# Sums of sixteen weighed products in a tree-routed feed-forward layer, with the places of a column laid side by side

## The chip, the cores and the metric

The kernel runs on the eight cores of one Trainium2 chip. Each core takes one row of the batch and no data passes between the cores. The metric is the device time of the slowest core in microseconds, and lower is better.

## The reference, cut to what matters

A convolution, two recurrent layers and a projection come first; they take the first two thirds of the time and the change doesn't touch them. The last layer is a tree of nodes of depth 7. Every token walks down eight nodes, and its output is the sum over these nodes of the node's matrix product, weighed with a gelu of the node's score:

```python
for _ in range(DEPTH + 1):
    all_nodes.append(current)
    score = jnp.einsum('td,td->t', flat_x, w1s[current]) + b1s[current]
    ...
    current = current * 2 + choice + 1
path_weights = jax.nn.gelu(jnp.abs(logits), approximate=False)
for i in range(DEPTH + 1):
    t_i = jnp.einsum('td,tdo->to', flat_x, w2s[nodes_i]) + b2s[nodes_i]
    out = out + t_i * path_weights[:, i][:, None]
```

## The kernel before, in words

In the last layer the tokens of a core are sorted by the third-level node that they reach into nine slot tiles of 128 tokens (SLOT_TILES, i = 0 to 8). For each tile TensorE computes 16 candidate products of 64 channels (PLACES = 16, CH = 64) into a pair of PSUM banks, p_y[i % 2], place after place: word 64·s + c holds channel c of place s. Each place has a coefficient per token (coef), which is zero or a weight of the path. The weighed products go to SBUF (weighed, two buffers in the space called early), and are summed over the 16 places:

- For the tiles of POOL_SUMS (0 to 5 and 7) VectorE multiplies (weigh, L898) and GpSimd adds. GpSimd halves the 16 places to 8 (L514), and in three more steps to 4, 2 and 1 (L519, outputs of 256, 128 and 64 words), adds the bias (L522), and makes the high and the low float16 half of the result (L523 and L524). These seven instructions are a turn of GpSimd below. Each waits for the one before it.
- For tiles 6 and 8 (DVE_SUMS) VectorE does all of it in weigh_and_sum: it multiplies (L938), sums the 16 places with a tensor_reduce (L941), adds the bias (L946), and makes the halves (L952 or L949 and L950, then L953). Tile 8 is done in two steps of 8 places, so that the first runs while TensorE is at the second bank.

The order on each engine is the order of the code, and semaphores tie the engines together. weigh(i) waits for TensorE's products of tile i (s_y), and for GpSimd having read the buffer, that is for L514 of tile i-2 (s_halved). TensorE's products(i) wait until the banks of tile i-2 are read: for weigh(i-2) (s_weighed), or, for tile 8, for the halves of tile 6 (s_ys_last). Between the weighings, VectorE makes the masked inputs for TensorE's next products (mask_x, L888, in the order of MASK_ORDER) and the matrices that bring sorted tokens back (bring_back, L870). TensorE brings back each tile's result (unsort), and at the very end VectorE adds the residual (L977) and the output is stored.

The buffers before are weighed[p, buffer, place, channel] and summed[p, place, channel].

Of the kernel before, what the change touches and what calls it, by code (L numbers as in the profile page):

```python
# [16 lines left out]
ALU = mybir.AluOpType  # L17
# [3 lines left out]
P = 128  # L21
CORES, SIN, CH, K = 8, 750, 64, 16
# [48 lines left out]
EARLY = 6144  # L71
# [13 lines left out]
PLACES = 16  # L85
BANK_PLACES = PLACES // 2
# [75 lines left out]
def tower(nc, phases, taps, x, biases, weights, w2_top, w2, b2, out):  # L162
    with ExitStack() as ctx:
        def sb(name, shape, dt=F32):
            return ctx.enter_context(nc.sbuf_tensor(name, shape, dt))

        def sem(name):
            return ctx.enter_context(nc.semaphore(name))
# [3 lines left out]
        early = sb("early", [P, EARLY])  # L172
# [36 lines left out]
        def bias(name):  # L209
# [66 lines left out]
        total = sb("total", [P, 2, CH])  # L276
        y_bias = x_words[:, SLOT_TILES * PATH:SLOT_TILES * (PATH + CH)].rearrange("p (i c) -> p i c", c=CH)
# [10 lines left out]

        x_mask = w2_f[:, :, :].rearrange("p q c -> p (q c)").bitcast(F16)[:, 0:2 * COPIES * 2 * CSLOTS].rearrange(
            "p (b k a n) -> p b k a n", b=2, k=COPIES, a=2)  # L290
        weighed = early[:, EARLY - 2 * PLACES * CH:].rearrange("p (b s c) -> p b s c", b=2, s=PLACES)
        assert TILES * SLOTS // 2 <= EARLY - 2 * PLACES * CH
        summed = sb("summed", [P, BANK_PLACES, CH])
        ys = sb("ys", [P, SLOT_TILES, 2, CH], F16)
        y_out = xn

# [18 lines left out]
        p_y = [pairs01, pairs23]  # L315
# [33 lines left out]
        s_y, s_weighed, s_halved, s_gates, s_gT, s_gTc, s_b2, s_b2c, s_to_token, s_ys = [sem(n) for n in (  # L349
            "y_done weighed_ready weighed_used gates_ready gates_transposed gatesT_ready biases_done "  # L350
            "biases_ready to_token_ready ys_ready").split()]
# [54 lines left out]
        def _(pool):  # L406
            done, step = [0], [0]
# [6 lines left out]
            def link(ins):  # L414
                step[0] += 1
                ins.then_inc(s_plink, 1)
                pool.wait_ge(s_plink, step[0])
# [63 lines left out]
            for i in range(SLOT_TILES):  # L481
                last = pool.memset(four_to[:, i:i + 1], float(GROUPS ** i))
# [22 lines left out]
            for m in range(1, SUB_LEVELS):  # L505
                a, n = TOP + 2 ** m - 1, 2 ** m
                last = pool.tensor_tensor(gates[:, :, a:a + n], mask[:, :, n:2 * n],
                                          pw[:, :, TOP + m:TOP + m + 1].broadcast_to([P, SLOT_TILES, n]), ALU.mult)
            last.then_inc(s_gates, 1)

            for j, i in enumerate(POOL_SUMS):
                pool.wait_ge(s_weighed, j + 1)
                half = BANK_PLACES
                pool.tensor_tensor(summed[:, :, :], weighed[:, i % 2, 0:half, :], weighed[:, i % 2, half:, :],  # L514
                                   ALU.add).then_inc(s_halved, 1)
                pool.wait_ge(s_halved, j + 1)
                while half > 1:
                    half //= 2
                    link(pool.tensor_tensor(summed[:, 0:half, :], summed[:, 0:half, :], summed[:, half:2 * half, :],  # L519
                                            ALU.add))  # L520
                pool.wait_ge(s_b2c, i // CHUNK + 1)
                link(pool.tensor_tensor(summed[:, 0, :], summed[:, 0, :], y_bias[:, i, :], ALU.add))  # L522
                link(pool.tensor_copy(ys[:, i, 0, :], summed[:, 0, :]))  # L523
                pool.tensor_tensor(ys[:, i, 1, :], summed[:, 0, :], ys[:, i, 0, :], ALU.subtract).then_inc(s_ys, 1)  # L524
                pool.wait_ge(s_ys, j + 1)

        @block.vector
        def _(dve):
            v = nc.vector
            chain = [0]  # L530

            def link(ins):
                chain[0] += 1
                ins.then_inc(s_link, 1)
                dve.wait_ge(s_link, chain[0])
# [357 lines left out]
            def weigh(i):  # L893

                dve.wait_ge(s_y, POOL_SUMS.index(i) + 1)
                if i >= 2:
                    dve.wait_ge(s_halved, POOL_SUMS.index(i - 2) + 1)
                v.tensor_tensor(weighed[:, i % 2, :, :], p_y[i % 2][:, :].rearrange("p (s c) -> p s c", c=CH),  # L898
                                coef[:, i, :].unsqueeze(2).broadcast_to([P, PLACES, CH]),
                                ALU.mult).then_inc(s_weighed, 1)  # L900

# [5 lines left out]
            for m in range(1, SUB_LEVELS):  # L907
# [3 lines left out]
                last = v.tensor_reduce(plog[:, :, TOP + m:TOP + m + 1], picked[:, :, n - 1:2 * n - 1], AX.X, ALU.add)  # L911
# [10 lines left out]
            for m, groups in ((2, 2), (4, 4)):  # L922
                at = PLACE0[m]
                last = v.tensor_tensor(
                    coef[:, :, at:at + 2 * groups].rearrange("p i (l g) -> p i l g", l=2),
                    mask[:, :, groups:2 * groups].unsqueeze(2).broadcast_to([P, SLOT_TILES, 2, groups]),
                    pw[:, :, TOP + m:TOP + m + 2].unsqueeze(3).broadcast_to([P, SLOT_TILES, 2, groups]), ALU.mult)
            link(last)
            def weigh_and_sum(i):

                steps = 2 if i == SLOT_TILES - 1 else 1
                n = PLACES // steps
                for step in range(steps):
                    here = slice(step * n, (step + 1) * n)
                    dve.wait_ge(s_y_last, 2 * DVE_SUMS.index(i) + (step + 1) * 2 // steps)
                    if i - 2 in POOL_SUMS and step == 0:
                        dve.wait_ge(s_halved, POOL_SUMS.index(i - 2) + 1)
                    link(v.tensor_tensor(weighed[:, i % 2, here, :],  # L938
                                         p_y[i % 2][:, step * n * CH:(step + 1) * n * CH].rearrange("p (s c) -> p s c", c=CH),
                                         coef[:, i, here].unsqueeze(2).broadcast_to([P, n, CH]), ALU.mult))  # L940
                    last = v.tensor_reduce(total[:, step, :], weighed[:, i % 2, here, :].rearrange("p s c -> p c s"),  # L941
                                           AX.X, ALU.add)
                    if step == 0:
                        link(last)
                        dve.wait_ge(s_b2c, i // CHUNK + 1)
                        last = v.tensor_tensor(total[:, 0, :], total[:, 0, :], y_bias[:, i, :], ALU.add)  # L946
                    link(last)
                if steps == 2:
                    v.tensor_tensor(ys[:, i, 0, :], total[:, 0, :], total[:, 1, :], ALU.add)  # L949
                    link(v.tensor_tensor(total[:, 0, :], total[:, 0, :], total[:, 1, :], ALU.add))  # L950
                else:
                    link(v.tensor_copy(ys[:, i, 0, :], total[:, 0, :]))  # L952
                v.tensor_tensor(ys[:, i, 1, :], total[:, 0, :], ys[:, i, 0, :], ALU.subtract).then_inc(s_ys_last, 1)  # L953
                dve.wait_ge(s_ys_last, DVE_SUMS.index(i) + 1)


            for c, order in enumerate(MASK_ORDER):
                tile, pair = c * CHUNK, 0 if c else MASKS_EARLY
                for step in order:
                    if step == "w":  # L960
                        weigh(tile)
                        tile += 1
                    else:
                        mask_x(c + 1, pair)
                        pair += 1
                if c == 0:
                    for i in range(BACK_EARLY, SLOT_TILES):
                        bring_back(i)
            for i in range((CHUNKS - 1) * CHUNK, SLOT_TILES):
                if i in POOL_SUMS:  # L970
                    weigh(i)
                else:
                    weigh_and_sum(i)
# [560 lines left out]
```

## Time and profile before

| | |
|---|---|
| median of 3 runs | 144.01 us (143.03 to 146.22) |
| profiled execution | 143.04 us |
| its span, slowest core | 141.3 us (138.6 to 141.3 over the cores) |
| TensorE busy | 113.4 us, 80% |
| VectorE busy | 104.2 us, 74% |
| ScalarE busy | 58.5 us, 41% |
| GpSimd busy | 56.0 us, 40% |

The busy shares are averages over stages that have different limits. The change lies in the last 41 us of the span, where the sums are made; there GpSimd is busy from 101.7 us to 135.6 us almost without a gap. What lies around the span (1.7 us of the profiled execution) is not on any engine.

### The profile page before, as it was taken

What the parts mean: (1) busy time and instruction counts of PE and PEld (TensorE: products, weight loads), DVE (VectorE), ACT (ScalarE), POOL (GpSimd) and SP (SyncE); (2) the same over time, 40 slices, a digit from 0 to 9 for tenths busy, and PEclk for the clock granted to TensorE, in tenths of its full rate; (3) what the DMA queues carried; (4) which work ended last, traced back from release to release, by engine and by line L of the source; (5) the groups of instructions that cost most, each with busy time, mean ns of one, the idle gap of its engine ahead of it and who ended that gap; (6) DMA issues with size and microseconds to landing.
All of it is one profiled execution on the core that took longest, in us unless ns stands there. A gap on an engine that the chain in (4) does not pass through costs nothing.

```text
span 141.3 us, 5507 instructions; the slowest of 8 cores (138.6 to 141.3 us)
## 1 busy us (share of the span) xinstructions
PE 113.4 (80%) x2234; PEld 93.4 (66%) x2234; DVE 104.2 (74%) x278; ACT 58.5 (41%) x186; POOL 56.0 (40%) x121
## 2 busy tenths in 40 slices
PE   5939129999999999887877993987999999961971
PEld 5829118998999988886433461364888799850771
DVE  3791388946877777488858969998799995379761
ACT  3442504775666655555225281934365351000000
POOL 7235089970000000021110000300998898888830
PEclk9999955999999999999999999758999999999599
DMA  5868144555444530000000000000000000000001
GB/s 75 254 147 189 18 112 144 153 141 155 137 120 107 140 115 5 5 5 0 7 0 7 0 5 0 2 0 0 5 0 0 5 0 5 0 0 0 5 0 56
DMA packets 3777, 7.48 MB, mean 53 GB/s; under 512 B 1511, under 2 KB 1960, under 8 KB 3752
## 3 DMA queue, kind: packets, MB, share of 16 engines
q1 hardware_dynamic: 3752, 7.12, 18.9%
q8 instruction: 19, 0.31, 1.0%
q14 instruction: 6, 0.05, 0.1%
HBM read 6.92 MB, written 0.20 MB: 50 GB/s over the span
## 4 chain that ended last, share of the span: by engine, by line
PE 45%; DVE 20%; POOL 13%; ACT 5%; SPq 5%; issue 5%; DMA 4%; DVEq 0%; ACTq 0%; POOLq 0%
PE pairs L1108 40%; POOL summed L519 5%; DMA early<-weights_dram 4%; POOL summed L514 4%; PE bank L1108 4%; SPq L377 3%; DVE early L870 2%; DVE total L941 2%; POOL summed L522 2%; DVE h_lo L607 2%; DVE early L938 1%; ACT h_hi L1008 1%; POOL ys L523 1%; DVE xp L707 1%; ACT w_hi L991 1%
## 5 line engine op out<-in xcount | busy, mean ns | idle before, releaser
L1108 PE MATMUL pairs<-h_hi,w_hi 128*128 128x49 f16 x492 | 34.7, 186 | 0.0
L1108 PE MATMUL pairs<-w_p,w_f 128*128 x270 | 29.2, 265 | 0.6 <-DVE w_f L888 0.6
L1008 ACT ACTIVATE h_hi<-pairs 128x98 f16<-128x98 f32 x82 | 19.9, 256 | 18.8 <-PE pairs L1108 17.9
L1108 PEld LDWEIGHTS pairs<-h_hi,w_hi 128*128 128x128 f16 x492 | 25.9, 98 | 1.3 <-issue 0.6
L1108 PEld LDWEIGHTS pairs<-w_p,w_f 128*128 128x128 f16 x270 | 23.4, 104 | 4.9 <-issue 1.3
L1108 PE MATMUL pairs<-h_hi,w_lo 128*128 128x49 f16 x324 | 25.9, 183 | 0.4 <-issue 0.4
L1108 PE MATMUL pairs<-h_lo,w_hi 128*128 128x49 f16 x324 | 23.8, 184 | 1.2 <-DVE h_lo L607 0.6
L607 DVE TENSOR_TENSOR h_lo<-h_f,h_hi 128x98 f16<-128x98 f32 x52 | 13.5, 262 | 10.0 <-ACT h_f L1010 9.6
L1108 PEld LDWEIGHTS pairs<-h_lo,w_hi 128*128 128x128 f16 x324 | 17.8, 96 | 2.4 <-DVE h_lo L607 1.2
L1108 PEld LDWEIGHTS pairs<-h_hi,w_lo 128*128 128x128 f16 x324 | 18.6, 96 | 0.8 <-issue 0.8
L490 POOL TENSOR_TENSOR rs<-rs,mhalf 128x2 f32<-128x2 f32 (+1 forms) x4 | 2.7, 674 | 37.5 <-DVE rs L698 37.5
L888 DVE TENSOR_TENSOR w_f<-xs,keep 128x1536 f16<-128x1536 f16 x15 | 16.0, 1095 | 0.7 <-ACT keep L1066 0.7
L1066 ACT ACTIVATE keep<-pairs 128x768 f16<-128x768 f32 x15 | 11.9, 806 | 7.6 <-PE pairs L1108 7.0
L1108 PE MATMUL pairs<-ones_k,bias_k 128*128 128x49 f16 x82 | 13.6, 186 | 1.1 <-DVE h_lo L607 0.8
L519 POOL TENSOR_TENSOR summed<-summed 128x256 f32<-128x256 f32 (+2 forms) x21 | 13.6, 649 | 1.6
L1010 ACT ACTIVATE h_f<-pairs 128x98 f32<-128x98 f32 x52 | 12.9, 248 | 0.0
L633 DVE SCALAR_TENSOR_TENSOR w_p<-w_f,w_p 128x256 f16<-128x256 f32 (+4 forms) x25 | 12.1, 483 | 0.6 <-ACT w_p L1047 0.4
L898 DVE TENSOR_TENSOR early<-pairs,coef 128x1024 f32<-128x1024 f32 x7 | 8.5, 1221 | 3.2 <-POOL summed L514 1.9
L1108 PE MATMUL pairs<-x1s,w_hi 128*128 128x49 f16 x82 | 10.0, 188 | 0.6 <-ACT x1s L999 0.6
L1108 PE MATMUL pairs<-x1b,w_lo 66*128 66x49 f16 x82 | 9.9, 187 | 0.0
L1108 PE MATMUL pairs<-bitsT,sel 128*128 128x384 f16 x30 | 8.4, 375 | 1.5 <-ACT keep L1066 1.2
L514 POOL TENSOR_TENSOR summed<-early 128x512 f32<-128x512 f32 x7 | 8.8, 1264 | 0.5
(210 smaller groups left out, 237.2 us busy)
## 6 DMA issues: line engine op xcount, KB each, us to landing
w_f<-w_dram SPq DMA_DIRECT2D x4, 512.0 KB, 3.9
w_f<-w_dram SPq DMA_DIRECT2D x4, 480.0 KB, 3.9
early<-taps_dram SPq DMA_DIRECT2D x1, 512.0 KB, 4.7
early<-weights_dram SPq DMA_DIRECT2D x1, 512.0 KB, 6.2
early<-x_dram SPq DMA_DIRECT2D x1, 414.0 KB, 5.8
early<-weights_dram SPq DMA_DIRECT2D x1, 384.0 KB, 7.5
w2t_f<-w_top_dram SPq DMA_DIRECT2D x2, 192.0 KB, 3.9
early<-x_dram SPq DMA_DIRECT2D x1, 311.0 KB, 6.3
```

The lines of the kernel that those rows point to most:

```text
L377: sp.dma_start(w_f32[:, part], weights[:, part]).then_inc(s_wload[i], 16)
L514: pool.tensor_tensor(summed[:, :, :], weighed[:, i % 2, 0:half, :], weighed[:, i % 2, half:, :], ALU.add).then_inc(s_halved, 1)
L519: link(pool.tensor_tensor(summed[:, 0:half, :], summed[:, 0:half, :], summed[:, half:2 * half, :], ALU.add))
L522: link(pool.tensor_tensor(summed[:, 0, :], summed[:, 0, :], y_bias[:, i, :], ALU.add))
L607: return v.tensor_tensor(h_lo[l][:, :, to:to + SEG], full, h_hi[l][:, :, to:to + SEG], ALU.subtract)
L633: return v.scalar_tensor_tensor(parts[:, :, 1, :], full, WSCALE, parts[:, :, 0, :], ALU.mult, ALU.subtract)
L888: v.tensor_tensor(x_mask[:, c % 2, 2 * q:2 * q + 2, :, :], xs[:, :, c * CSLOTS:(c + 1) * CSLOTS].unsqueeze(1).broadcast_to([P, 2, 2, CSLOTS]),
L898: v.tensor_tensor(weighed[:, i % 2, :, :], p_y[i % 2][:, :].rearrange("p (s c) -> p s c", c=CH), coef[:, i, :].unsqueeze(2).broadcast_to([ ...
L1008: a.activation(h_hi[l][:, :, to:to + SEG], z, ACT.Tanh, scale=1 / WSCALE).then_inc(hi_ready, 1)
L1010: a.activation(full, z, ACT.Tanh, scale=1 / WSCALE).then_inc(full_ready, 1)
L1066: a.activation(keep[:, n % KEEPS, :, :], p_bits[bits_bank(n)[0]][:, :, 0:CSLOTS], ACT.Copy).then_inc(s_keep, 1)
L1108: return mm(z, w, x, start=start, stop=True, skip_group_check=True)
```

## The change

The weighed products are stored with the 16 places of a channel as neighbours, weighed[p, buffer, channel, place], and the partial sums likewise, summed[p, channel, place]. VectorE's multiplications read PSUM in the same order as before and so write each word 64 bytes (16 words) behind the last; L898 and L938 do that. The reduction L941 reads neighbouring words, where it read words 256 bytes apart. GpSimd's additions read runs of 8, 4 and 2 neighbours in place of one long run, and write likewise; from the last addition on, single words 32 bytes apart are read and written (the last L519, and L522), and L523 and L524 read them. The numbers of words, the instructions and their order on each engine are the same.

```diff
-        weighed = early[...].rearrange("p (b s c) -> p b s c", b=2, s=PLACES)
+        weighed = early[...].rearrange("p (b c s) -> p b c s", b=2, s=PLACES)
-        summed = sb("summed", [P, BANK_PLACES, CH])
+        summed = sb("summed", [P, CH, BANK_PLACES])
...
# GpSimd
-                pool.tensor_tensor(summed[:, :, :], weighed[:, i % 2, 0:half, :], weighed[:, i % 2, half:, :],
+                pool.tensor_tensor(summed[:, :, :], weighed[:, i % 2, :, 0:half], weighed[:, i % 2, :, half:],
                                    ALU.add).then_inc(s_halved, 1)
...
-                    link(pool.tensor_tensor(summed[:, 0:half, :], summed[:, 0:half, :], summed[:, half:2 * half, :],
+                    link(pool.tensor_tensor(summed[:, :, 0:half], summed[:, :, 0:half], summed[:, :, half:2 * half],
                                             ALU.add))
                 pool.wait_ge(s_b2c, i // CHUNK + 1)
-                link(pool.tensor_tensor(summed[:, 0, :], summed[:, 0, :], y_bias[:, i, :], ALU.add))
-                link(pool.tensor_copy(ys[:, i, 0, :], summed[:, 0, :]))
-                pool.tensor_tensor(ys[:, i, 1, :], summed[:, 0, :], ys[:, i, 0, :], ALU.subtract).then_inc(s_ys, 1)
+                link(pool.tensor_tensor(summed[:, :, 0], summed[:, :, 0], y_bias[:, i, :], ALU.add))
+                link(pool.tensor_copy(ys[:, i, 0, :], summed[:, :, 0]))
+                pool.tensor_tensor(ys[:, i, 1, :], summed[:, :, 0], ys[:, i, 0, :], ALU.subtract).then_inc(s_ys, 1)
...
# VectorE, weigh(i)
-                v.tensor_tensor(weighed[:, i % 2, :, :], p_y[i % 2][:, :].rearrange("p (s c) -> p s c", c=CH),
+                v.tensor_tensor(weighed[:, i % 2, :, :].rearrange("p c s -> p s c"), p_y[i % 2][:, :].rearrange("p (s c) -> p s c", c=CH),
...
# VectorE, weigh_and_sum(i)
-                    link(v.tensor_tensor(weighed[:, i % 2, here, :],
+                    link(v.tensor_tensor(weighed[:, i % 2, :, here].rearrange("p c s -> p s c"),
...
-                    last = v.tensor_reduce(total[:, step, :], weighed[:, i % 2, here, :].rearrange("p s c -> p c s"),
+                    last = v.tensor_reduce(total[:, step, :], weighed[:, i % 2, :, here],
                                            AX.X, ALU.add)
```

## Rows read from the trace of the kernel before

**Rows 1.** The page: its head, and the chain that ended last by engine.
```profile
span 141.3 us, 5507 instructions; the slowest of 8 cores (138.6 to 141.3 us)
...
PE 45%; DVE 20%; POOL 13%; ACT 5%; SPq 5%; issue 5%; DMA 4%; DVEq 0%; ACTq 0%; POOLq 0%
```

**Rows 2.** The chain in order of time, 124 to 136 us: start, us, what.
```profile
124.64 1.24 DVE early L938
...
125.90 1.89 DVE total L941
...
127.82 0.95 DVE total L946
...
128.79 0.75 DVE ys L952
...
129.56 0.54 DVE ys L953
...
130.35 4.83 PE pairs L1108 x32
...
135.27 0.70 DVE early L938
```

**Rows 3.** Timeline of VectorE, its weighings: start, us, what, idle before it.
```profile
100.35 1.22 DVE L898 TENSOR_TENSOR early<-pairs,coef 128x1024 f32<-128x1024 f32 x1
102.64 1.23 DVE L898 TENSOR_TENSOR early<-pairs,coef 128x1024 f32<-128x1024 f32 x1 [1.07 <-PE pairs L1108]
...
120.51 1.23 DVE L898 TENSOR_TENSOR early<-pairs,coef 128x1024 f32<-128x1024 f32 x1 [1.92 <-POOL summed L514]
124.64 1.23 DVE L938 TENSOR_TENSOR early<-pairs,coef 128x1024 f32<-128x1024 f32 x1 [2.91 <-POOL summed L514]
```

**Rows 4.** Timeline of GpSimd: start of the first turn, and the fifth turn.
```profile
101.68 1.26 POOL L514 TENSOR_TENSOR summed<-early 128x512 f32<-128x512 f32 x1
...
123.28 1.26 POOL L514 TENSOR_TENSOR summed<-early 128x512 f32<-128x512 f32 x1
124.62 1.66 POOL L519 TENSOR_TENSOR summed<-summed 128x256 f32<-128x256 f32 x3
...
127.41 1.26 POOL L514 TENSOR_TENSOR summed<-early 128x512 f32<-128x512 f32 x1
```

**Rows 5.** Groups of VectorE with shapes apart: busy, mean ns of one, idle before.
```profile
L898 DVE TENSOR_TENSOR early<-pairs,coef 128x1024 f32<-128x1024 f32 x7 | 8.5, 1221 | 3.2 <-POOL summed L514 1.9 <-PE pairs L1108 1.2
L941 DVE TENSOR_REDUCE total<-early 128x64 f32<-128x512 f32 x2 | 2.1, 1043 | 0.1
L941 DVE TENSOR_REDUCE total<-early 128x64 f32<-128x1024 f32 x1 | 1.9, 1880 | 0.0
L938 DVE TENSOR_TENSOR early<-pairs,coef 128x512 f32<-128x512 f32 x2 | 1.4, 692 | 1.8 <-PE pairs L1108 1.8
L855 DVE TENSOR_REDUCE bits<-mask 128x72 f16<-128x288 f32 x1 | 0.6, 628 | 0.0
```

**Rows 6.** Groups of GpSimd with shapes apart.
```profile
L501 POOL TENSOR_TENSOR gates<-mask,x_p 128x567 f32<-128x567 f32 x1 | 1.4, 1390 | 16.7 <-DVE bits L855 16.7
L431 POOL MEMSET h_hi<- 128x28 f16 x2 | 0.5, 226 | 0.0
L430 POOL MEMSET h_hi<- 128x98 f16 x2 | 0.4, 186 | 0.0
L504 POOL COPY gates<-pw 128x27 f32<-128x27 f32 x1 | 0.2, 220 | 9.3 <-DVE pw L918 9.3
L484 POOL MEMSET mask<- 128x18 f32 x1 | 0.1, 119 | 0.1
```

**Rows 7.** Tile total: duration ns min/median/max, first and last start, forms.
```profile
L946 DVE TENSOR_TENSOR total<-total,x_p x2: 336/638/939, 127.8 to 133.9; 128x64 f32<-128x64 f32 x2
```

**Rows 8.** Windows: us, busy of PE, PEld, DVE, ACT, POOL, then PEclk.
```profile
124.60:130.30 5.70, 1.52 (x23) 1.28 (x21) 5.49 (x6) 0.00 (x0) 4.99 (x10) 1.00 0.00 0
130.30:135.20 4.90, 4.85 (x39) 3.82 (x40) 3.12 (x4) 0.00 (x0) 4.22 (x10) 0.65 0.02 3
```

More of the change, by code:

```diff
@@ L290, in tower @@
             "p (b k a n) -> p b k a n", b=2, k=COPIES, a=2)
-        weighed = early[:, EARLY - 2 * PLACES * CH:].rearrange("p (b s c) -> p b s c", b=2, s=PLACES)
+        weighed = early[:, EARLY - 2 * PLACES * CH:].rearrange("p (b c s) -> p b c s", b=2, s=PLACES)
         assert TILES * SLOTS // 2 <= EARLY - 2 * PLACES * CH
-        summed = sb("summed", [P, BANK_PLACES, CH])
+        summed = sb("summed", [P, CH, BANK_PLACES])
         ys = sb("ys", [P, SLOT_TILES, 2, CH], F16)
```

## The prediction

> **What bounds the kernel now.** I read the page's chain by engine first. It says that TensorE carries 45% of the span, VectorE 20% and GpSimd 13% [rows 1]. That is an average, and the change lies in the last stage alone, so I read the chain again in order of time from 100 us on. There GpSimd is the pace. It starts its first turn at 101.68 us, as soon as the first weighing is done (100.35 us plus 1.22), and then never stops [rows 3, 4]. An undisturbed turn is 127.41 - 123.28 = 4.13 us [rows 4]; the first three took some 5.3 to 6.1 us each (6.09 between the first two starts of L514), since the masks of VectorE, which read two operands from SBUF, hold its instructions up. VectorE waits for GpSimd: 1.92 us ahead of weigh(5) and 2.91 us ahead of tile 6's multiplication, both for L514 of the tile two before, whose buffer it must reuse; 1.07 us ahead of weigh(1) is a wait for TensorE [rows 3]. When L514 of the fifth turn (tile 4) has ended at 124.55 us, the chain leaves GpSimd: tile 6 on VectorE (124.64 to 130.10), then TensorE's products of tile 8, which wait for tile 6's halves, 4.83 us, then tile 8's second step on VectorE [rows 2], a last bringing back and the store. So these stand on the path: the first weighing; four full turns of GpSimd and the L514 of a fifth; tile 6 on VectorE; the products of tile 8; and half of tile 8 on VectorE.
>
> **What each part costs.** The change keeps all counts of words and all orders. What changes is how far one word lies from the next, so I look for rows in which that distance alone differs.
>
> *VectorE, reading.* L941 over 1024 words takes 1880 ns and over 512 takes 1043 ns: (1880 - 1043) / 512 = 1.63 ns a word, at a distance of 256 bytes. L855 reads words 32 bytes apart: 288 of them in 628 ns, and with the same fixed part (1043 - 512 x 1.63 = 208 ns) that is 1.46 ns a word or more. L898 and L938 read and write neighbours: (1221 - 692) / 512 = 1.03 ns a word [rows 5]. So a word without its neighbour costs about 0.6 ns more than one beside it. After the change L941 reads neighbours, and should cost what L898 and L938 cost at the same count: 1.22 in place of 1.88 us (-0.66) in tile 6, and 0.69 in place of 1.04 us (-0.35) in each step of tile 8.
>
> *VectorE, writing.* L898 and L938 now write single words 64 bytes apart. No row of this trace writes many single words from VectorE. The lower bound is nothing (the write side hides it; it can't be a gain, as the rate of 1.03 ns is that of neighbours already). The nearest rows are the reads above, and I take their 0.6 ns: 1024 x 0.6 = +0.60 us for each of the eight full multiplications, +0.30 for each half of tile 8. The upper bound is open; the furthest row that bears on it is GpSimd's memset of single half-words, (226 - 186) ns more for 28 words than for 98 in long runs [rows 6], which shows that writing single words can cost several ns each.
>
> A rule of the Trainium skill speaks against the change here: in "Vector Engine (DVE) Microarchitecture Reference", section "5.2 Measured stream behaviour on trn2", a port keeps its rate only on runs of two adjacent words from an 8-byte boundary, and a destination alone that steps +24 words costs 2.50 ns a word (one that hops 4 KiB costs 1.71). The reads of this trace agree with the milder figure. By the harsher one the multiplication would rise by an estimated 1.5 us; that is the first rival below.
>
> *GpSimd.* Runs cost nothing in the rows that have them. L501 works on 9 runs of 63 words at 1390 / 567 = 2.45 ns a word, L514 on one run at 1264 / 512 = 2.47. L504 copies 9 runs of 3 words in 220 ns; L484 writes 9 pairs in 119 ns [rows 4, 6]. So I cost L514 and the first two L519 (runs of 8, 4, 2) at nothing. The last L519 reads two streams of single words and writes one, L522 reads one and writes one, L523 and L524 read one each: seven streams of 64 single words. With VectorE's 0.6 ns this is 7 x 64 x 0.6 = +0.27 us a turn. The lower bound is 0. The upper: L431 writes 28 single half-words in 226 ns, L430 98 in two runs in 186; at 0.9 ns a word for the latter, the 28 singles cost some 3.7 ns a word more, 0.24 us for 64, and in all four instructions +0.95 us a turn.
>
> The page "GPSIMD Engine Reference" of the Trainium skill, section "Performance pitfalls for Q7 kernels", puts reads that step over 8 bytes at about one cycle more an element, which for the four instructions is an estimated 0.2 us a turn; the path would be some 0.3 us shorter than with my 0.27.
>
> *What of it lies on the path.* (1) First weighing: +0.60 (GpSimd stands idle until it ends). (2) Four turns of GpSimd: 4 x 0.27 = +1.08. (3) Tile 6: +0.60 - 0.66 = -0.06 on VectorE itself, but behind it the two-operand additions of VectorE and the instructions of GpSimd take turns. L946 took 939 ns here and 336 ns in tile 8 [rows 7], since L514 of the sixth turn (127.41 to 128.67) was under way when it came at 127.82; L952 and L953 then stood behind the next L519s in the same manner (0.75 and 0.54 us, where the like of them take 0.23). Their end is set by GpSimd's steps, which come one turn's 0.27 us later. So tile 6 is worth +0.27, and even a reduction that is 0.66 us faster gives back only about 0.3. (4) TensorE's products of tile 8: no change. They run at a granted clock of 0.65 of full speed, the lower level of 1.2 GHz for a part, after 4.2 us in which TensorE stood still [rows 8]; the wait ahead of them stays about as long, since the products of tile 7 move back with weigh(5). (5) Tile 8's second step: +0.30 - 0.35 = -0.05. The first step is over about 1 us before TensorE is (L946 of tile 8 ends at 134.22, the products at 135.18), so it is hidden.
> Sum: 0.60 + 1.08 + 0.27 + 0 - 0.05 = +1.9 us.
>
> *What hides the rest.* The other weighings, 1 to 5, are +3.0 us of VectorE together. They are covered by its idle time ahead of w(1), w(5) and tile 6: 1.07 + 1.92 + 2.91 = 5.9 us [rows 3]. TensorE waits for masks behind them in the queue: the last mask comes at 120.8 instead of 118.6 us, within about half a microsecond of when the second half of tile 6's products wants it, and tile 6 has 1.9 us of room there. The seventh turn of GpSimd (tile 7) ended at 135.6 and is wanted at 137.7 us: with its own +0.6 and +0.27 it stays just inside. Where this cover ends is worked out in the first rival.
>
> The profiled execution took 143.04 us (span 141.3 plus 1.7), so the changed one should take 144.9. The median of the runs before is 144.01, 0.97 above the profiled one; against that median the same sum gives **145.9 us**, which I predict.
>
> **The rivals.**
> *The write side costs much more than the read side (slower).* Let a full multiplication be longer by d. From 100.35 us to the end of weigh(5) at 121.74 VectorE works 21.39 - 1.07 - 1.92 = 18.4 us; with six multiplications longer it is free at 118.75 + 6d. L514 of tile 4 ends at 124.55 + d + 1.08. These are equal at d = 1.4 us: up to there GpSimd remains the pace and a larger d costs d once plus half of it at the end (d = 1.0 gives 1.0 + 1.35 + 0.15 = +2.5 us; 2% is 2.9 us); beyond it VectorE is the bound and each 0.1 us costs 0.7. At d = 1.5 tile 6 starts 3.1 us later, its multiplication and reduction take 0.84 more, about 0.4 of hold-ups goes, and the last step adds 0.4: +4.0 us, **148.0**. For it: nothing in the trace shows a write of single words on VectorE to be as cheap as a read. Against it: reads at 32 and at 256 bytes cost the same 0.6 ns at most.
> *GpSimd pays per single word as in its memset.* 0.95 us a turn: 0.60 + 5 x 0.95 - 0.05 = +5.3 us, **149.3**. For it L431; against it, that row is of half-words, and pairs of full words in L484 cost next to nothing.
> *Single words are free on both sides.* Then only the faster reductions are left: -0.3 in tile 6 (the rest is lost to the taking of turns) and -0.35 in tile 8: **143.4**. Against it stands L941 itself, whose single words do cost. That the change makes GpSimd's additions faster has nothing for it: its rate is the same in long and in short runs.
>
> **How the numbers follow.** The forecast has 0.46, the dear write 0.32, the dear GpSimd 0.10, free words 0.12. The range of 8 in 10 runs from 143.3 (everything free) to 149.0 (d of 1.5 to 1.6 together with the forecast's cost of GpSimd). About 2% is what a measurement of this kernel can tell from no change. Slower by over 2% are the two dear cases, most of the time, and a tenth of the forecast's: 0.42. Faster by over 2% would need 2.9 us, while all gains together are 0.65 to 1.0 us: 0.03. Within 2%: 0.55. The forecast's own range is 144.6 to 147.0.
>
> **What the changed profile would show.** L898 at 1.82 us (1.22 before; 2.7 by the first rival); L941 at 1.22 and 0.69 us; the last L519, L522, L523 and L524 together some 0.27 us longer where undisturbed, and L514 still 1.26; turns of GpSimd of 4.4 us; the wait ahead of weigh(5) shrunk to about 1 us, with that ahead of tile 6 still there and ended by L514. If that last wait is gone, VectorE is the bound. I am wrong if L514 or the first L519s grow (runs do cost), if L898 is over 2.6 us, or if TensorE's waits in the stage let its clock fall.

## The result and the profile after

The changed kernel took 146.16 us (median of 4 runs, 145.23 to 146.76), the kernel before 144.78 (4 runs). The ratio is 1.0134, 95% interval [1.0082, 1.0187]: slower, by less than 2%. Two further comparisons gave 1.0102 [1.0041, 1.0163] and 1.0000 [0.9949, 1.0051], and the kernel before against itself 0.9996 [0.9944, 1.0048]. An execution of a kernel is in a fast or in a slower state; the ratios compare fast ones, while medians and ranges are over all of them. So the three comparisons of the whole time put the cost anywhere from nothing to 1.3%, and their intervals reach from -0.5% to +1.9%. What it costs has to be read inside the trace.

The profiled execution took 145.23 us, with a span of 143.5. The chain that ended last, by engine, answers to [rows 1]:

```profile
span 143.5 us, 5507 instructions; the slowest of 8 cores (140.1 to 143.5 us)
...
PE 52%; DVE 21%; POOL 5%; ACT 5%; issue 5%; SPq 4%; DMA 4%; DVEq 0%; ACTq 0%; POOLq 0%
```

GpSimd's share seems to have fallen from 13 to 5%. It has not become less of a limit, as the rest of this section shows. The timeline of VectorE (start, us, what, idle before it) answers to [rows 2, 3]:

```profile
102.28 1.89 DVE L898 TENSOR_TENSOR early<-pairs,coef 128x1024 f32<-128x1024 f32 x1 [1.50 <-PE pairs L1108]
104.57 1.92 DVE L898 TENSOR_TENSOR early<-pairs,coef 128x1024 f32<-128x1024 f32 x1 [0.40 <-PE pairs L1108]
...
123.17 1.91 DVE L898 TENSOR_TENSOR early<-pairs,coef 128x1024 f32<-128x1024 f32 x1 [1.22 <-POOL summed L514]
127.37 1.92 DVE L938 TENSOR_TENSOR early<-pairs,coef 128x1024 f32<-128x1024 f32 x1 [2.29 <-POOL summed L514]
129.32 1.22 DVE L941 TENSOR_REDUCE total<-early 128x64 f32<-128x1024 f32 x1
130.57 0.97 DVE L946 TENSOR_TENSOR total<-total,x_p 128x64 f32<-128x64 f32 x1
131.58 0.74 DVE L952 CAST ys<-total 128x64 f16<-128x64 f32 x1
132.35 0.47 DVE L953 TENSOR_TENSOR ys<-total,ys 128x64 f16<-128x64 f32 x1
```

The multiplications take 1.9 us, and the reduction 1.22. VectorE still waits for L514 ahead of weigh(5) and of tile 6, for 0.6 to 0.7 us less than before: GpSimd is still the pace there. But the first weighing starts at 102.28 us, where it started at 100.35. Nothing ahead of it was edited; this core's TensorE was late with the products of tile 0.

That is not why the chain passes through TensorE for longer. The chain leaves GpSimd where the bias rows of a tile come from TensorE and ScalarE (x_p, L1076) at about the moment at which GpSimd's last L519 starts. In the kernel before that is in the first turn, in the changed one in the third (start, us, what):

```profile
104.71 0.34 ACT x_p L1076
105.08 0.02 POOLq L521
105.12 0.92 POOL summed L519
```
```profile
119.23 0.34 ACT x_p L1076
119.59 0.02 POOLq L521
119.63 0.32 POOL summed L519
```

In the changed kernel GpSimd did not stand idle there: its timeline has the three L519 of that turn back to back.

```profile
117.15 2.79 POOL L519 TENSOR_TENSOR summed<-summed 128x256 f32<-128x256 f32 x3
```

On seven of the eight cores of this execution the share is 5 or 6%, also on core 0, where the first weighing did not wait for TensorE, and on the eighth it is 15%. The shares of the chain say little here; the pieces of the stage below say more.

The same timeline of GpSimd, first and fifth turn, with the one before the first weighing, answers to [rows 4]:

```profile
99.93 1.79 POOL L507 TENSOR_TENSOR gates<-mask,pw 128x144 f32<-128x144 f32 x2
104.24 1.26 POOL L514 TENSOR_TENSOR summed<-early 128x512 f32<-128x512 f32 x1 [2.52 <-DVE early L898]
...
126.01 1.26 POOL L514 TENSOR_TENSOR summed<-early 128x512 f32<-128x512 f32 x1
127.34 1.60 POOL L519 TENSOR_TENSOR summed<-summed 128x256 f32<-128x256 f32 x3
129.02 0.35 POOL L522 TENSOR_TENSOR summed<-summed,x_p 128x64 f32<-128x64 f32 x1
129.43 0.29 POOL L523 CAST ys<-summed 128x64 f16<-128x64 f32 x1
129.80 0.33 POOL L524 TENSOR_TENSOR ys<-summed,ys 128x64 f16<-128x64 f32 x1
130.21 1.25 POOL L514 TENSOR_TENSOR summed<-early 128x512 f32<-128x512 f32 x1
```

An undisturbed turn is 130.21 - 126.01 = 4.20 us, 0.07 more than before. In the kernel before the like of the rows L519 to L524 are:

```profile
132.88 1.66 POOL L519 TENSOR_TENSOR summed<-summed 128x256 f32<-128x256 f32 x3
134.62 0.29 POOL L522 TENSOR_TENSOR summed<-summed,x_p 128x64 f32<-128x64 f32 x1
134.97 0.24 POOL L523 CAST ys<-summed 128x64 f16<-128x64 f32 x1
135.29 0.30 POOL L524 TENSOR_TENSOR ys<-summed,ys 128x64 f16<-128x64 f32 x1
```

So L522 to L524 rose by 0.03 to 0.06 us each, and the three L519 together fell by 0.06.

**The stage, piece by piece.** Cores start the first weighing anywhere between 96 and 102 us in either kernel, so whole spans hide a difference of 1 us. Measured from the start of the first weighing on its own core, the stage repeats well. Means over the eight cores, in us, from the timelines:

| kernel | first weighing to first L514 | to tile 6's halves (L953) | to tile 8's second multiplication | to the last instruction | sum |
|---|---|---|---|---|---|
| before | 1.41 | 28.34 | 4.98 | 3.73 | 38.46 |
| before, again | 1.42 | 28.29 | 5.00 | 3.74 | 38.44 |
| after | 1.98 | 28.56 | 4.74 | 3.73 | 39.01 |
| after, second | 1.98 | 28.56 | 5.01 | 3.73 | 39.28 |
| after, third | 1.98 | 28.56 | 5.41 | 3.73 | 39.67 |

The first two columns and the fourth are the same to 0.05 us in every execution. The change moves the first by +0.57, the second by +0.25, the fourth by 0: **+0.8 us**, 0.55% of the time. The third column, TensorE's products of tile 8, shows no shift of its own: 5.05 us as the mean of the three changed executions against 4.99 of the two before. It varies from one execution to the next; experiment 10 shows the granted clock behind one such spread.

### The profile page after: what moved, and what is told of

Its sections match the earlier page's. It is cut to its first block, busy times and chain, and to the rows that moved or that the text cites. A ratio compares the mean times of both kernels' runs of the same rounds, so it can differ in the third digit from the quotient of the medians.

```text
span 143.5 us, 5507 instructions; the slowest of 8 cores (140.1 to 143.5 us)
## 1 busy us (share of the span) xinstructions
PE 117.3 (82%) x2234; PEld 95.5 (67%) x2234; DVE 108.1 (75%) x278; ACT 58.3 (41%) x186; POOL 55.8 (39%) x121
## 4 chain that ended last, share of the span: by engine, by line
PE 52%; DVE 21%; POOL 5%; ACT 5%; issue 5%; SPq 4%; DMA 4%; DVEq 0%; ACTq 0%; POOLq 0%
PE pairs L1108 46%; PE bank L1108 5%; DMA early<-weights_dram 4%; SPq L377 2%; DVE early L870 2%; POOL summed L514 2%; DVE early L938 2%; DVE h_lo L607 1%; DVE total L941 1%; POOL summed L519 1%; DVE w_f L888 1%; ACT keep L1066 1%; ACT w_hi L991 1%; ACT h_hi L1008 1%; DVE xp L594 1%
## 5 line engine op out<-in xcount | busy, mean ns | idle before, releaser
L1108 PE MATMUL pairs<-w_p,w_f 128*128 x270 | 30.9, 268 | 0.9 <-DVE w_f L888 0.9
L1108 PEld LDWEIGHTS pairs<-w_p,w_f 128*128 128x128 f16 x270 | 24.0, 104 | 6.4 <-issue 1.7
L1108 PEld LDWEIGHTS pairs<-h_hi,w_hi 128*128 128x128 f16 x492 | 26.4, 100 | 1.3 <-issue 0.6
L888 DVE TENSOR_TENSOR w_f<-xs,keep 128x1536 f16<-128x1536 f16 x15 | 15.5, 1070 | 0.6 <-ACT keep L1066 0.6
L898 DVE TENSOR_TENSOR early<-pairs,coef 128x1024 f32<-128x1024 f32 x7 | 13.3, 1905 | 3.2 <-PE pairs L1108 1.9
L519 POOL TENSOR_TENSOR summed<-summed 128x256 f32<-128x256 f32 (+2 forms) x21 | 13.2, 627 | 1.6
L514 POOL TENSOR_TENSOR summed<-early 128x512 f32<-128x512 f32 x7 | 9.4, 1347 | 3.5 <-DVE early L898 3.1
L1108 PE MATMUL pairs<-ident_h 128*128 128x128 f16 x78 | 6.9, 271 | 3.0 <-POOL ident_h L420 1.6
```

Of the source, the lines that this page charges most:

```text
L514: pool.tensor_tensor(summed[:, :, :], weighed[:, i % 2, :, 0:half], weighed[:, i % 2, :, half:], ALU.add).then_inc(s_halved, 1)
L519: link(pool.tensor_tensor(summed[:, :, 0:half], summed[:, :, 0:half], summed[:, :, half:2 * half], ALU.add))
L888: v.tensor_tensor(x_mask[:, c % 2, 2 * q:2 * q + 2, :, :], xs[:, :, c * CSLOTS:(c + 1) * CSLOTS].unsqueeze(1).broadcast_to([P, 2, 2, CSLOTS]),
L898: v.tensor_tensor(weighed[:, i % 2, :, :].rearrange("p c s -> p s c"), p_y[i % 2][:, :].rearrange("p (s c) -> p s c", c=CH), coef[:, i, :] ...
L1108: return mm(z, w, x, start=start, stop=True, skip_group_check=True)
```

## The experiments

"The stage" is the sum in the table above; "head" below is its first two columns, which hardly vary (29.73 us in the kernel before, 30.54 in the changed one).

**1. The kernel before, against itself.** No edit.

> The kernel before, unchanged, against itself. The profiled run of the changed kernel starts its first weighing 1.9 us later (mean of the cores 100.6 against 98.7 us), which no edit explains, and from there to the last instruction it is only 0.55 us longer (39.01 against 38.46 us, mean of the cores). Theory A (the 1.9 us ahead of the stage are the spread between executions, mostly of the recurrence): this kernel's time differs from its own by up to 1% in either direction, its first weighing starts anywhere from 98 to 101 us, and the stage stays 38.4 to 38.6 us. Rival B (the start is fixed and the change moves it): the first weighing starts at 98.7 us again.

Ratio 0.9996 [0.9944, 1.0048] over 12 runs that ranged from 142.2 to 147.66 us. The first weighing started at 99.2 us as a mean (96.3 to 101.7 over the cores), stage 38.44. So the start moved by 0.5 us with no edit at all, less than the 1.9 us in question; over all fourteen profiled executions of this document its mean is anywhere from 98.4 to 100.6 us, without regard to the edit. That fits Theory A.

**2. The changed kernel again.** No edit.

> The changed kernel, unchanged. Theory A: the stage is again 39.0 us, 0.55 longer than before, and the ratio of whole times comes down towards 1.004. Rival B: the first weighing starts at 100.6 us again and the ratio stays at 1.013.

Ratio 1.0102 [1.0041, 1.0163]; the first weighing at 98.7 us as a mean, as early as in the first run of the kernel before. So the late start of Rival B falls. The ratio did not come down to 1.004, and the interval holds 1.013 as well. The stage was 39.28, not 39.0: the head is the same 30.54, and the 0.27 us more are the third column.

**3. Multiplying in the order of the new layout.** VectorE writes neighbours and reads PSUM 256 bytes apart:

```diff
-v.tensor_tensor(weighed[:, i % 2, :, :].rearrange("p c s -> p s c"), p_y[i % 2][:, :].rearrange("p (s c) -> p s c", c=CH),
-                coef[:, i, :].unsqueeze(2).broadcast_to([P, PLACES, CH]), ...
+v.tensor_tensor(weighed[:, i % 2, :, :], p_y[i % 2][:, :].rearrange("p (s c) -> p c s", c=CH),
+                coef[:, i, :].unsqueeze(1).broadcast_to([P, CH, PLACES]), ...
```

> The layout of the changed kernel, but VectorE multiplies in the order of that layout: it writes neighbours and reads PSUM in single words 256 bytes apart. Theory (the 0.68 us that a full multiplication grew by are the single words written to SBUF): if PSUM reads have no such price, it goes back to 1.22 us, the reductions stay at 1.22 and 0.69, and the stage becomes 38.0 to 38.3 us, shorter than before. Rival (any stream of single words costs the same, in PSUM too): the multiplication stays at 1.8 to 1.9 us and the stage at 39.0.

Ratio to the kernel before 1.001 [0.9976, 1.0045], stage 38.12: 0.3 us less than before, 0.9 less than the changed kernel. All of the 0.3 is in the last column (3.38). The head, 29.80, is not shorter than before: tile 6 took 0.5 us less, and the first four turns of GpSimd 0.5 us more (22.02 against 21.52); experiment 4 comes back to these. The groups by shape (busy, mean ns of one):

```profile
L898 DVE TENSOR_TENSOR early<-pairs,coef 128x1024 f32<-128x1024 f32 x7 | 8.5, 1220 | 4.1 <-POOL summed L514 2.8 <-PE pairs L1108 1.2
L941 DVE TENSOR_REDUCE total<-early 128x64 f32<-128x512 f32 x2 | 1.4, 686 | 0.1
L941 DVE TENSOR_REDUCE total<-early 128x64 f32<-128x1024 f32 x1 | 1.2, 1220 | 0.0
```

Against 1905 ns in the changed kernel, 1220 is the price of neighbours, though PSUM is read in single words. The 0.68 us are the writes to SBUF, and the rival falls.

**4. GpSimd's sums alone in the new layout.** VectorE as before; L514 writes `summed[:, :, :].rearrange("p c s -> p s c")`, and all behind it is as in the changed kernel.

> Only GpSimd's partial sums in the new layout; VectorE writes as before. L514 reads two long runs and writes 512 single words 32 bytes apart. Theory (GpSimd's price of single words is small: its last instructions rose by 0.03 to 0.06 us for 64 words): L514 grows by no more than 0.1 to 0.4 us, and the stage by at most four or five times that. Rival (writing single words costs GpSimd 3.7 ns each, as the memset of half-words suggests): L514 takes 3.2 us and the stage is 8 us longer.

L514 took 1272 ns at the least and 1280 as a median: 512 single words are written for 16 ns, and the rival is out. The head was 0.66 us longer, and the stage 0.71 (39.16). That is inside the bound of the expectation, but it is not the four or five growths of L514 from which the bound was made, which would be under 0.1 us. An undisturbed turn is 4.23 us, 0.1 more than before; the extra lies in the first and third turn (+0.2 and +0.3 us), where VectorE's masks (L888) fall on GpSimd's instructions at other places. The third turn begins with an L514 that starts together with a mask, and takes 2.07 us:

```profile
114.92 2.89 DVE L888 TENSOR_TENSOR w_f<-xs,keep 128x1536 f16<-128x1536 f16 x2
```
```profile
114.93 2.07 POOL L514 TENSOR_TENSOR summed<-early 128x512 f32<-128x512 f32 x1
```

In the changed kernel, where the multiplications are longer, it is the L514 of the fourth turn:

```profile
121.21 1.85 POOL L514 TENSOR_TENSOR summed<-early 128x512 f32<-128x512 f32 x1
```

The first four turns, as means over the cores, show what this is worth:

| kernel | 1 | 2 | 3 | 4 | together |
|---|---|---|---|---|---|
| before | 6.01 | 5.33 | 6.04 | 4.14 | 21.52 |
| GpSimd's sums alone changed (4) | 6.21 | 5.41 | 6.34 | 4.23 | 22.19 |
| changed | 6.13 | 5.40 | 5.41 | 4.80 | 21.74 |

So the new layout costs GpSimd 0.67 us on the path while VectorE's multiplications are short, and 0.22 when they are long: the longer multiplications move the masks, and with them 0.45 us of hold-ups go.

**5. By tiles.** The changed layout, multiplication and sums for some tiles only: `near` is the new view of the same words, and for tiles in a set the code takes it in place of `weighed`.

```diff
+near = early[:, EARLY - 2 * PLACES * CH:].rearrange("p (b c s) -> p b c s", b=2, s=PLACES)
...
-v.tensor_tensor(weighed[:, i % 2, :, :], p_y...
+v.tensor_tensor(near[:, i % 2, :, :].rearrange("p c s -> p s c") if i in NEAR else weighed[:, i % 2, :, :], p_y...
```

NEAR = (0,), the first weighing and its turn:

> The changed layout for tile 0 alone (its weighing and GpSimd's sums of it); all other tiles as before. Theory (the first weighing is on the path with its whole growth, less what GpSimd still had to do for the gates, and the turns of GpSimd grow by under 0.1 us): the stage, from the start of the first weighing to the last instruction, is 0.5 to 0.7 us longer than before (38.45), and the rest of the changed kernel's difference nearly vanishes. Rival (the growth of the other weighings is on the path too, by masks that come late): 0.3 us or less for this tile alone.

Head 30.29, +0.56: as expected, all of it ahead of the first L514 (1.98 us against 1.41). The stage was 38.92, +0.47, just under the expected 0.5 to 0.7, with a third column of 4.90.

NEAR = (1, 2, 3, 4, 5):

> The changed layout for tiles 1 to 5 alone. VectorE has 5 x 0.68 = 3.4 us more to do, all of it ahead of tile 6. Theory (it is covered by VectorE's idle time, and GpSimd's turns grow by 0.05 us each): the stage is 0.1 to 0.3 us longer than before. Rival (late masks hold up TensorE or GpSimd): 0.6 us or more.

Head 29.93, +0.20: five multiplications with 3.4 us more of VectorE hold nothing up, and what is left is GpSimd's four turns, +0.20 together. They are not four times +0.05: as in the changed kernel, the third is 0.63 shorter and the fourth 0.66 longer. The whole stage was 38.78, +0.33, just over the expected 0.3, of which +0.13 is the third column.

NEAR = (6, 8):

> The changed layout, with single words written, for tiles 6 and 8 alone; GpSimd works as before. Theory: the multiplications grow by as much as the reductions shrink (0.68 against 0.66, 0.35 against 0.35), so the stage stays at 38.45 us within 0.1. Rival (the writes weigh more, or waits behind them): 0.3 us longer.

Head 29.74, last column 3.72: no change, since 1896 + 1220 ns are within 0.01 us of 1225 + 1880. The three add up to 0.56 + 0.20 + 0.01 = 0.77, and the changed kernel has 0.81. By tiles nothing is left over. By engines the parts do not add up so, as experiment 4 shows.

**6. Half the distance.** `weighed` as [buffer, half, channel, 8 places], so that words are written 32 bytes apart and L514 reads two unbroken runs.

> The changed layout cut in two halves of eight places, so that VectorE writes single words 32 bytes apart instead of 64, and L514 reads two unbroken runs. Theory (the price of a single word doesn't depend on its distance once that is over 8 bytes): L898 stays at 1.90 us, L514 at 1.26. Rival (the nearer, the dearer, or the cheaper): L898 at 2.5 us or at 1.5 us.

```profile
L898 DVE TENSOR_TENSOR early<-pairs,coef 128x1024 f32<-128x1024 f32 x7 | 14.2, 2021 | 1.5 <-POOL summed L514 1.2 <-PE pairs L1110 0.3
```

2.02 us, 6% more than at 64 bytes: between the theory and its rival, and nearer to the theory. An undisturbed L514 took 1.26 us as expected. Head 30.72. Its whole time, 149.19 us in a single run, came from one core that began the stage at 106 us.

**7. Pairs.** `weighed` as [buffer, 8 pairs, channel, 2]: VectorE writes every second word, GpSimd adds long runs and at the end the two words of each pair.

> Another layout: two places of a channel side by side, eight pairs one after the other. VectorE writes every second word (8 bytes apart), its reductions read pairs, GpSimd's first three additions read and write long runs as before and only the last adds the two of a pair. Theory (a price is paid where a word's neighbour within 8 bytes is not of the stream; a distance of 8 bytes costs nothing, as in the scores' comparison that writes every second word at 1.0 ns): L898 at 1.22 us, L941 at 1.22 and 0.69, stage 0.3 us shorter than before. Rival (every word that is not a neighbour costs 0.67 ns): L898 at 1.9 us.

```profile
L899 DVE TENSOR_TENSOR early<-pairs,coef 128x1024 f32<-128x1024 f32 x7 | 8.5, 1221 | 3.3 <-POOL summed L514 1.9 <-PE pairs L1110 1.2
L943 DVE TENSOR_REDUCE total<-early 128x64 f32<-128x1024 f32 x1 | 1.2, 1220 | 0.0
```

As expected: 8 bytes apart is written at full rate, and a reduction that reads pairs is as fast as one that reads runs of 16. Head 29.26, stage 38.01, 0.4 us shorter than before.

**8. GpSimd reading single words.** VectorE as in the changed kernel; L514 adds `weighed[:, i % 2, :, 0:half].rearrange("p c s -> p s c")` to the other half into the old `summed`.

> VectorE as in the changed kernel, GpSimd's partial sums in the old layout: L514 reads two streams of single words 64 bytes apart and writes a long run, and the instructions behind it are those of before. Theory (reading a single word costs GpSimd 0.1 to 0.4 ns, from 0.05 us for the 64 words of L523): L514 at 1.3 to 1.7 us, the turn at 4.2 to 4.5. Rival (0.6 ns for each word of each stream, as on VectorE): L514 at 1.9 us, stage 2 to 3 us longer than the changed kernel's.

Both missed. The trace's summary of L514 (min/median/max in ns) and one turn:

```profile
L514 POOL TENSOR_TENSOR summed<-early x7: 2172/2183/2771, 104.8 to 140.5; 128x512 f32<-128x512 f32 x7
```
```profile
129.80 2.18 POOL L514 TENSOR_TENSOR summed<-early 128x512 f32<-128x512 f32 x1
132.06 1.66 POOL L520 TENSOR_TENSOR summed<-summed 128x256 f32<-128x256 f32 x3
```

(2183 - 1264) / 1024 = 0.9 ns for each single word read. The turn became 5.06 us, the stage 44.88, the whole 151.67 us against 144.98 for the kernel before beside it. This is what it costs when VectorE writes single words and GpSimd reads them singly as well; in the changed kernel GpSimd reads runs.

**9. Keeping only what gains.** GpSimd's tiles as before; tiles 6 and 8 in the new layout with the multiplication of experiment 3.

> GpSimd's tiles as in the kernel before; tiles 6 and 8, which VectorE sums itself, in the changed layout, with the multiplication reading PSUM 256 bytes apart and writing neighbours. Theory: both reductions keep their gain (1.88 to 1.22, 1.04 to 0.69) and no instruction gets dearer, the turns stay at 4.13 us: the stage is 0.5 to 0.7 us shorter than before, some of tile 6's gain being lost to the taking of turns with GpSimd; whole time 0.4% less, hardly to be told from the spread between runs. Rival (all of tile 6's gain is lost in waits for GpSimd): 0.35 us.

Head 29.21 (-0.52), last column 3.37 (-0.36): -0.9 us of what repeats. The stage was 37.84, the whole 143.66 against 144.43 as medians, ratio 0.9993 [0.9939, 1.0047]: not to be told from no change. The third column was 5.26 this time. In this run and in run 7, the two with a head about 0.5 us shorter, it is 5.26 and 5.38, and on no core under 5.03, where the shortest core of the two runs before and of the three changed ones is at 4.62 to 4.73. So TensorE may give back part of what is gained ahead of it; one profiled execution of each doesn't show it. How the rest of tile 6's gain is lost shows in VectorE's timeline:

```profile
126.73 1.22 DVE L942 TENSOR_REDUCE total<-early 128x64 f32<-128x1024 f32 x1
127.98 0.27 DVE L947 TENSOR_TENSOR total<-total,x_p 128x64 f32<-128x64 f32 x1
128.28 1.27 DVE L953 CAST ys<-total 128x64 f16<-128x64 f32 x1
129.59 0.80 DVE L954 TENSOR_TENSOR ys<-total,ys 128x64 f16<-128x64 f32 x1
```

The addition of the bias now slips in ahead of GpSimd's L514 (0.27 us where it took 0.94), and the cast behind it is held up for as long as that runs (1.27 where it took 0.73).

**10. The changed kernel a third time.**

> The changed kernel once more. The two comparisons so far gave 1.013 and 1.010 for the whole time, while the stage alone is 0.55 and 0.84 us longer (means of the cores), 0.4 to 0.6% of the time. Theory (the stage is all that the change moves; the rest is the spread of the recurrence between executions): the ratio is 1.004 to 1.007, and the mean start of the first weighing lies between 98 and 101 us. Rival (something ahead of the stage is slower too): 1.010 or more, and the first weighing at 100 us or later.

Ratio 1.0000 [0.9949, 1.0051], first weighing at 98.8 us, head 30.54 once more, stage 39.67 by its third column. The rival falls; the ratio came out below what the theory gave as well, by less than the half width of its interval. This run also shows a third column that differs between cores, and the clock with it. Windows over the products of tile 8 on two of its cores (the number before the last two is the granted clock), core 0 and then core 5:

```profile
129.60:135.20 5.60, 5.51 (x36) 4.26 (x37) 3.92 (x4) 0.00 (x0) 4.44 (x10) 0.50 0.01 3
```
```profile
128.10:132.60 4.50, 4.40 (x43) 3.75 (x44) 3.96 (x5) 0.00 (x0) 3.52 (x7) 0.68 0.02 4
```

The same work, after the same wait of 3.8 us: at 0.50, the 1.2 GHz level, throughout in one core, and at 0.68 in the other, where it rose to 2.4 GHz on the way. The third column of these two is 5.91 and 4.64 us, and over all cores of the execution it is 4.64 to 5.97, a spread of 1.3 us.

## Why the prediction was right, and which of its terms were not

The direction, the range and the statement that it stays within 2% held, and 145.9 us forecast stands against 146.16 measured. The nearness of the two is luck: the prediction added 1.9 us to 144.01, the comparison gave 1.38 more than 144.78, and of these the path gave 0.8. For the rest the spread between executions is large enough. The mechanism held in its first half, a first weighing on the path and a GpSimd that stays the pace, and not in what GpSimd's own instructions pay.

- **Multiplication, +0.60.** Measured +0.68 (1905 - 1221 ns), and +0.35 for a half. Slope from 512 to 1024 words (1905 - 1039) / 512 = 1.69 ns a word, against 1.63 for the reads of [rows 5]. Taking the price of the write from that of the read was right. The Trainium skill's harsher figure ("Vector Engine (DVE) Microarchitecture Reference", section 5.2, 2.50 ns for a destination stepping +24 words) did not come true at steps of 16 and 8 words (1.69 and, from 2017 and 1093 ns, 1.80); its 1.71 for a destination that hops 4 KiB does agree. Its rule of adjacent pairs agrees for the reductions of experiment 7, which read pairs at full rate; the writes of that experiment, every second word, have no adjacent pair and kept the full rate all the same (1221 ns), so there the measurement goes before the rule.
- **Reductions, -0.66 and -0.35.** Measured 1880 to 1219 and 1043 to 685 ns. Right.
- **Term 1, the first weighing on the path.** It counted +0.57 and not +0.68. The statement that GpSimd stands idle until it ends was wrong in the kernel before: L507, the last of the gates, ran until about 101.7 us there, so 0.1 us of the growth was covered.
- **Term 2, four turns of GpSimd at +0.27: the step that failed.** A turn grew by 0.07 us, and the four on the path by 0.22 together, in place of 1.08. Seven streams at VectorE's 0.6 ns was too simple: writing single words costs GpSimd next to nothing (experiment 4), the last L519, which reads two such streams, did not grow (0.32 us before, 0.31 after), and the second became 0.06 us shorter (0.46 to 0.40). What one stream read singly costs was judged about right: 0.05 us for L523, 0.8 ns a word. That agrees with the one more cycle an element of the Trainium skill's page "GPSIMD Engine Reference", section "Performance pitfalls for Q7 kernels", an estimated 0.83 ns at that page's 1.2 GHz; the 0.2 us a turn that the prediction worked out from it did not come true. Why the last L519 escapes, when L514 pays 0.9 ns for each single word in experiment 8, no run shows. That the four turns grew by so little is in part a second piece of luck: the prediction did not reckon that longer multiplications move the masks, and with the old multiplications the same four turns grew by 0.67 us (experiment 4).
- **Term 3, tile 6, +0.27.** From the fifth L514 to tile 6's halves it took 6.82 us in both kernels, so this term was 0.0. VectorE's own part, +0.60 - 0.66, came out as forecast (experiment 5). The reason for the +0.27, that GpSimd's steps set the end of these instructions, does not hold: in experiment 9 the reduction became 0.66 us shorter and 0.52 of it arrived, where 0.3 was forecast. VectorE's three instructions behind it took 2.34 us in place of 2.20; the hold-ups changed places and cost 0.14 more.
- **Terms 4 and 5.** The last step: 3.73 us in both kernels, as forecast. The products of tile 8 do vary, with the clock, by as much as the change itself is worth, which the forecast took as fixed. TensorE's wait ahead of them, which was to stay, is 3.7 to 3.8 us in the changed kernel and was 4.2 to 4.3 in the kernel before.
- **The cover.** It held: 3.4 us more of VectorE in tiles 1 to 5, with GpSimd's sums of them changed as well, cost 0.20 us, no more than GpSimd's turns grew by. The wait ahead of weigh(5) is 1.22 us, forecast about 1.
- **The rivals.** The dear write fell with L898 at 1.9 us, the dear GpSimd with a turn of 4.20 us and with experiment 4, and single words free on both sides with L898 too; on GpSimd's side writing them is nearly free.

What stays open: why the first comparison gave 1.013 when the stage accounts for 0.55%. Everything ahead of the first weighing ranges over several microseconds between cores and executions of one and the same kernel, and of the three comparisons (1.013, 1.010, 1.000) the first lies above 1.0055 with its whole interval, and the whole interval of the third just below it. I take 1.0055 from the stage; that something else in the first comparison was slower isn't excluded.

## What to carry to other kernels

A layout that makes the reader's words neighbours makes the writer's words single, and here the two cost about the same, 0.66 and 0.68 us for 1024 words; look for a side on which distance is free, which was PSUM, or for a distance that is free, which was 8 bytes. Where two engines hand work over through SBUF, count a dearer instruction only where its engine is the one waited for: six of the eight dearer multiplications held nothing up, and tile 6's was paid for by its cheaper reduction. Ask also what a longer instruction moves: here it moved VectorE's masks against GpSimd's turns, and a test with GpSimd's side alone gave three times the cost. When executions spread by a few per cent, compare a stage from its own first instruction on each core; there a difference of 0.1 us can be read.

## What the runs showed of the hardware that was not expected

- VectorE reads single words 256 bytes apart from PSUM at full rate (1220 ns for 1024, the same as neighbours), while the same distance in SBUF costs 0.6 ns a word.
- VectorE's writes of single words took 1.90 us for 1024 at 64 bytes, 2.02 at 32 bytes and 1.22, the full rate, at 8 bytes.
- GpSimd writes single words 32 bytes apart for almost nothing (1280 against 1264 ns for 512) and reads them, 64 bytes apart, at 0.9 ns each more (2183 ns). Its addition of 64 words with two such streams, 32 bytes apart, took 0.31 us, with neighbours 0.32.
- An addition on GpSimd that takes 1.28 us took 2.07 when it started together with a mask of VectorE.
- The same products after the same wait took 4.6 us at a granted clock of 0.68 on one core and 5.9 at 0.50 on another of one execution.
